# First layer of an edge network in fp32 on two 64-row halves of the array, and more second-layer features in rounded pieces

**Profile.** How to read it: one execution, slowest core, us unless ns; L and a number is a source line. 1 busy time by engine, 2 the same in 40 slices (tenths; PEclk the granted TensorE clock), 3 DMA queues, 4 the chain that set the end, 5 groups by cost and what they waited for, 6 DMA issues and landing times.

```text
span 2211.0 us, 38948 instructions
## 1 busy us (share of the span) xinstructions
PE 2167.2 (98%) x12104; PEld 1914.4 (87%) x12104; DVE 2097.5 (95%) x4152; ACT 1592.7 (72%) x3112; POOL 1676.8 (76%) x1679
## 2 busy tenths in 40 slices
PE   4999999999999999999999999999999999999997
PEld 3888888888888888888888888888888888888886
DVE  7999999999999999999999999999999999999996
ACT  7677777777777777777777777777777777777774
POOL 7777777777777777777777777777777777777774
PEclk8999999999999999999999999999999999999999
DMA  9555555545555555455555555555445545545552
GB/s 319 167 154 152 156 157 153 157 156 156 155 160 152 159 156 157 151 160 155 155 154 152 163 157 154 151 158 163 151 152 162 160 151 154 157 153 161 151 160 68
DMA packets 136360, 349.31 MB, mean 158 GB/s; under 512 B 32018, under 2 KB 58324, under 8 KB 136148
## 3 DMA queue, kind: packets, MB, share of 16 engines
q0 software_dynamic: 77376, 211.39, 32.6%
q1 hardware_dynamic: 58772, 135.37, 18.8%
HBM read 333.82 MB, written 12.82 MB: 157 GB/s over the span
## 4 chain that ended last, share of the span: by engine, by line
PE 95%; DVE 2%; POOL 1%; issue 1%; ACT 1%; DMA 0%; SPq 0%; DVEq 0%; ACTq 0%
PE bank L856 31%; PE bank L872 17%; PE bank L850 9%; PE bank L852 8%; PE bank L854 8%; PE bank L828 8%; PE bank L829 8%; PE bank L889 2%; PE bank L903 2%; POOL x_sba L374 1%; PE bank L879 1%; DVE bank L694 1%; PE bank L896 1%; DVE mhl L704 0%; ACT ha L353 0%
## 5 line engine op out<-in xcount | busy, mean ns | idle before, releaser
L585 POOL DMA_INDIRECT hx<-gather_table,sidx x1612 | 1638.3, 1016 | 494.4 <-issue 448.8
L856 PE MATMUL bank<-wc,hf 128*128 128x256 f32 x3224 | 957.9, 378 | 0.0
L850 PE MATMUL bank<-wcr,hh 128*128 128x256 f32 x1612 | 706.6, 438 | 0.0
L694 DVE SCALAR_TENSOR_TENSOR bank<-bank,gt,hx 128x256 f32<-128x256 f32 x1612 | 676.4, 482 | 12.6 <-PE bank L856 12.4
L602 ACT COPY bank<-c 128x512 f32<-128x512 f32 x802 | 444.8, 587 | 183.8 <-DVE mhl L704 183.8
L704 DVE SCALAR_TENSOR_TENSOR mhl<-bank,mhl 128x512 fp32r<-128x512 f32 x806 | 517.3, 683 | 24.1 <-ACT mhl L609 18.2
L595 ACT ACTIVATE hh<-bank 128x512 fp32r<-128x512 f32 x403 | 241.0, 598 | 388.3 <-PE bank L829 386.0
L856 PEld LDWEIGHTS bank<-wc,hf 128*128 128x128 f32 x3224 | 492.0, 188 | 0.0
L609 ACT ACTIVATE mhl<-bank 128x512 fp32r<-128x512 f32 x806 | 449.1, 607 | 19.7 <-DVE bank L694 16.7
L852 PE MATMUL bank<-wcr,hh 128*128 128x256 f32 x1612 | 452.1, 280 | 0.0
L854 PE MATMUL bank<-wcr,hl 128*128 128x256 f32 x1612 | 450.4, 279 | 0.0
(11 more groups left out here) (103 smaller groups left out, 1225.5 us busy)
## 6 DMA issues: line engine op xcount, KB each, us to landing
raw<-in_attr_m SPq DMA_DIRECT2D x202, 512.0 KB, 3.7
hx<-gather_table,sidx POOLq DMA_INDIRECT x1612, 2.9
x_sba<-in_x SPq DMA_DIRECT2D x12, 512.0 KB, 8.8
gather_table<-x_sba SPq DMA_DIRECT2D x12, 512.0 KB, 7.9
xt<-in_x SPq DMA_DIRECT2D x48, 128.0 KB
out<-xt SPq DMA_DIRECT2D x48, 128.0 KB
dst_i<-in_dst_m SPq DMA_DIRECT2D x1, 805.5 KB
sidx<-in_src_m SPq DMA_DIRECT2D x1, 805.5 KB
```

What stands on the lines that cost most here:

```text
L585: eng.indirect_dma_start(out=hx[:, u % NX, j, :], out_offset=None, in_=tables, in_offset=bass.IndirectOffsetOnAxis(ap=sidx[:, t:t + 1], ax ...
L694: last = eng.scalar_tensor_tensor(out=b, in0=b, scalar=gt[:, t:t + 1], in1=hx[:, u % NX, 2 * q + j, :], op0=ALU.mult, op1=ALU.add)
L850: eng.matmul(o, hh[:, u % 2, e0:e0 + P], wcr[:, 0, :], start=False, stop=False, skip_group_check=seeded)
L856: last = eng.matmul(o, hf[:, u % 2, e0:e0 + P], wc[:, 1, :], start=False, stop=(j == 1), skip_group_check=seeded)
```

**Starting point.**

| what | value |
|---|---|
| median of 3 runs | 2214.6 us (2212.91 to 2218.81) |
| the profiled execution, its span | 2212.75 us, 2211.0 us |
| granted TensorE clock, mean | 0.994 |
| TensorE matmul busy | 2167.2 us (98%) |
| VectorE busy | 2097.5 us (95%) |
| ScalarE busy | 1592.7 us (72%) |
| GpSimd busy | 1676.8 us (76%), 448.8 us more put down to issue |
| chain that ended last | PE 95%, DVE 2%, POOL 1%, issue 1%, ACT 1% |
| VectorE `hl` from PSUM, 128x512 | 403 times, mean 682 ns |
| VectorE `mhl`, 128x512 | 806 times, mean 683 ns |
| ScalarE `hh`, 128x512 | 403 times, mean 598 ns |
| ScalarE `rhi`, 128x512 | 403 times, mean 635 ns |

**Task.**

```python
e = relu(raw @ W_e1.T + b_e1) @ W_e2.T + b_e2      # raw: E x 64, hidden: 256
gated = e * (clip(edge_attr[:, 0:1], 0, 1) + 0.01)
edge_emb = gated @ W_le.T + b_le
msg = relu(h[src] + edge_emb)                       # h = relu(layernorm(x))
aggr = segment_sum(msg, dst, 6250)
g = (h + aggr) @ W_g1.T + b_g1
out = x + relu(layernorm(g) * ln_g + ln_b) @ W_g2.T + b_g2
```

**Change tried.** The raw values are no longer rounded. They are laid out so that partitions 0 to 63 hold the 64 values of 256 edges and partitions 64 to 127 those of the next 256. The first layer takes four fp32 matmuls per unit, each on 64 partitions and 256 edges; the two halves write different PSUM banks. One activation reads both banks for 128 features and adds the bias. In units with u % 3 != 2, both feature groups are held in two rounded pieces, and each tile takes six fp32r matmuls and none in fp32; in the other units only the first group is, as before. `hl` is now made from `hf` and `hh` in SBUF, so `hf` is also made for the first group.

```diff
+                def pieces(u):
+                    return 1 if u % 3 == 2 else 2
+                def split(u):
+                    return sum(pieces(v) for v in range(u))
+                def feature(k):
+                    return pair[:, :, D * k:D * k + D]        # pair holds bank 0 and bank 1
+                def halves(tile):
+                    return tile.rearrange("p (h n) -> p h n", h=2)
...
                     def hidden_high(u):
-                        eng.wait_ge(r_l1, 2 * u + 1)
-                        eng.activation(hh[:, u % 2, :], LA[0][:, :], ACT.Relu).then_inc(r_hh, 1)
-                        eng.wait_ge(r_l1, 2 * u + 2)
-                        eng.activation(hf[:, u % 2, :], LA[1][:, :], ACT.Relu).then_inc(r_hf, 1)
+                        eng.wait_ge(r_l1, u + 1)
+                        for k in range(2):
+                            if k < pieces(u):
+                                eng.activation(halves(hh[:, u % 2, k, :]), feature(k), ACT.Relu, bias=b1[:, k:k + 1]).then_inc(r_hh, 1)
+                            eng.activation(halves(hf[:, u % 2, k, :]), feature(k), ACT.Relu, bias=b1[:, k:k + 1]).then_inc(r_hf, 1)
...
-                        if u + 4 < UNITS:
-                            raw_high(eng, u + 4)
...
                     def hidden_low(u):
-                        eng.wait_ge(r_hh, u + 1)
-                        eng.scalar_tensor_tensor(out=hl[:, u % 2, :], in0=LA[0][:, :], scalar=0.0,
-                                                 in1=hh[:, u % 2, :].bitcast(F32),
-                                                 op0=ALU.max, op1=ALU.subtract).then_inc(r_hl, 1)
+                        for k in range(pieces(u)):
+                            eng.wait_ge(r_hh, split(u) + k + 1)
+                            eng.wait_ge(r_hf, 2 * u + k + 1)
+                            eng.tensor_tensor(hl[:, u % 2, k, :], hf[:, u % 2, k, :], hh[:, u % 2, k, :].bitcast(F32),
+                                              ALU.subtract).then_inc(r_hl, 1)
...
-                        if u + 3 < UNITS:
-                            raw_low(eng, u + 3)
...
                     def first_layer(u):
+                        if u >= 1:
+                            eng.wait_ge(r_hf, 2 * u)
                         for k in range(2):
-                            if u >= 1:
-                                eng.wait_ge(r_hf if k else r_hl, u)
-                            eng.matmul(LA[k][:, :], w1r[:, 0, k * P:k * P + P], rhi[:, u % NM, :], start=True, stop=False)
-                            eng.matmul(LA[k][:, :], w1r[:, 1, k * P:k * P + P], rlo[:, u % NM, :],
-                                       start=False, stop=True).then_inc(r_l1, 1)
+                            for h in range(2):
+                                last = eng.matmul(LA[h][:, D * k:D * k + D], w1[F * h:F * h + F, k * P:k * P + P],
+                                                  part(u)[F * h:F * h + F], start=True, stop=True)
+                        last.then_inc(r_l1, 1)
...
-                                last = eng.matmul(o, hf[:, u % 2, e0:e0 + P], wc[:, 1, :],
-                                                  start=False, stop=(j == 1), skip_group_check=seeded)
+                                for k in range(pieces(u)):
+                                    eng.matmul(o, hh[:, u % 2, k, e0:e0 + P], wcr[:, 0, k, :], start=False, stop=False,
+                                               skip_group_check=seeded)
+                                    eng.matmul(o, hh[:, u % 2, k, e0:e0 + P], wcr[:, 1, k, :], start=False, stop=False,
+                                               skip_group_check=seeded)
+                                    last = eng.matmul(o, hl[:, u % 2, k, e0:e0 + P], wcr[:, 0, k, :], start=False,
+                                                      stop=(j == 1 and k == 1), skip_group_check=seeded)
+                                if pieces(u) == 1:
+                                    last = eng.matmul(o, hf[:, u % 2, 1, e0:e0 + P], wc[:, 1, :],
+                                                      start=False, stop=(j == 1), skip_group_check=seeded)
```

More of the change, by code:

```diff
@@ L34 @@
 LEAD = 3
-NM = 4
 FUSE = 7
-SPLIT = 9
 EDGES = 1
@@ L48, with gnn @@
 NODE_GROUPS = [(4 * g, min(4, NT - 4 * g)) for g in range((NT + 3) // 4)]
-def gnn(nc, x, src, dst, src_m, dst_m, pol_m, pol, first, attrT, attr_m, W_e1T, b_e1, b_e1r, W_e2, b_e2, W_leT, b_le,
+def gnn(nc, x, src, dst, src_m, dst_m, pol_m, pol, first, attrT, attr_m, W_e1T, b_e1, W_e2, b_e2, W_leT, b_le,
         W_g1T, b_g1, ln_g, ln_b, W_g2T, b_g2, out):
@@ L62, in sem @@
             return c.enter_context(nc.semaphore(name))
-        bank = [ctx.enter_context(nc.psum_tensor(f"bank{i}", [P, 512], F32)) for i in range(8)]
+        pair = ctx.enter_context(nc.psum_tensor("pair", [P, 2, 512], F32))
+        bank = [pair[:, 0, :], pair[:, 1, :]]
+        bank += [ctx.enter_context(nc.psum_tensor(f"bank{i}", [P, 512], F32)) for i in range(2, 8)]
         ident = sb("ident", [P, P])
@@ L69, in gnn @@
         w1 = sb("w1", [P, D])
-        w1r = sb("w1r", [P, 2, D], F32R)
-        wcr = sb("wcr", [P, 2, D], F32R)
+        wcr = sb("wcr", [P, 2, 2, D], F32R)
         c2r = sb("c2r", [P, D], F32R)
@@ L97, in setup @@
             wle = sb("wle", [P, 2, D], F32, c)
-            btmp = sb("btmp", [P, D], F32, c)
-            btmr = sb("btmr", [P, D], F32R, c)
             bg1 = sb("bg1", [1, D], F32, c)
@@ L120, in setup @@
                 (w1[0:F, :], W_e1T), (w1[F:P, :], W_e1T),
-                (btmp[0:1, :], b_e1r[None, :]), (btmp[32:33, :], b_e1r[None, :]),
                 (b1[:, :], b_e1),
@@ L155, in gpsimd @@
                 eng.memset(g2r[:, :].bitcast(F32), 0.0).then_inc(s_m, 1)
-                eng.memset(w1r[:, 1, :].bitcast(F32), 0.0).then_inc(s_m, 1)
                 eng.iota(iota_i[:, :], pattern=[[1, P]], base=0, channel_multiplier=0).then_inc(s_io, 1)
@@ L159, in gpsimd @@
                 eng.wait_ge(s_z, 3)
-                eng.wait_ge(s_m, 6)
+                eng.wait_ge(s_m, 5)
                 eng.wait_ge(s_io, 2)
@@ L189, in vector @@
                 yield
[L190 to L200, removed]
                 eng.wait_ge(s_c, 1)
@@ L205, in vector @@
                 eng.tensor_copy(c2r[0:1, :], c2[0:1, :])
-                link(eng, eng.tensor_copy(wcr[:, 0, :], wc[:, 0, :]))
+                link(eng, eng.tensor_copy(wcr[:, 0, :, :], wc[:, :, :]))
                 eng.tensor_tensor(c2r[32:33, :], c2[0:1, :], c2r[0:1, :].bitcast(F32), ALU.subtract)
-                eng.tensor_tensor(wcr[:, 1, :], wc[:, 0, :], wcr[:, 0, :].bitcast(F32),
+                eng.tensor_tensor(wcr[:, 1, :, :], wc[:, :, :], wcr[:, 0, :, :].bitcast(F32),
                                   ALU.subtract).then_inc(s_wt, 1)
@@ L401, in gnn @@
         r_load = [sem(f"r_load{i}") for i in range(NR)]
-        r_one = sem("r_one")
-        r_rh = sem("r_rh")
-        r_rl = sem("r_rl")
         r_l1 = sem("r_l1")
@@ L407, in gnn @@
         early = ExitStack()
-        raw = sb("raw", [P, NR, 1024], F32, early)
-        rhi = sb("rhi", [P, NM, 512], F32R, early)
-        rlo = sb("rlo", [P, NM, 512], F32R, early)
+        raw = sb("raw", [P, NR, 512], F32, early)
         def part(u):
-            return raw[:, (u // 2) % NR, 512 * (u % 2):512 * (u % 2) + 512]
+            return raw[:, (u // 2) % NR, 256 * (u % 2):256 * (u % 2) + 256]
         def loaded(eng, u):
@@ L419, in load_raw @@
             eng.dma_start(raw[:, n % NR, :], attr_m[n, :, :]).then_inc(r_load[n % NR], 16)
[L421 to L431, removed]
         def nodes_again():
@@ L475, in edge_path @@
                     b = nodes(c, "a", s_o1, s_oa, 0, cx)
-                hh = sb("hh", [P, 2, 512], F32R, c)
-                hl = sb("hl", [P, 2, 512], F32R, c)
-                hf = sb("hf", [P, 2, 512], F32, c)
+                hh = sb("hh", [P, 2, 2, 512], F32R, c)
+                hl = sb("hl", [P, 2, 2, 512], F32R, c)
+                hf = sb("hf", [P, 2, 2, 512], F32, c)
                 oh = sb("oh", [P, 3, 4, P], F32R, c)
@@ L557, in _ @@
                     for n in range(NR, (UNITS + 1) // 2):
-                        eng.wait_ge(r_rl, 2 * (n - NR) + 2)
+                        eng.wait_ge(r_l1, 2 * (n - NR) + 2)
                         load_raw(eng, n)
@@ L636, in _ @@
                     for g in b["scalar"](eng):
-                        if g == SPLIT:
-                            for u in range(2):
-                                raw_high(eng, u)
+                        pass
                     eng.wait_ge(s_o1, 16 * FIRST)
+                    eng.wait_ge(a["s_w"], a["n_w"])
                     hidden_high(0)
-                    raw_high(eng, 2)
-                    raw_high(eng, 3)
                     hidden_high(1)
-                    eng.wait_ge(s_wt, 2)
+                    eng.wait_ge(s_wt, 1)
                     for u in range(UNITS):
@@ L749, in finish @@
```

(33 more changed lines are left out.)

**Forecast.** It took TensorE, 98% busy, as the bound: 403 units of 5.29 us are 2130 us, plus about 80 us head and tail. A new shared limit of 5.2 us saves about 30 us, giving 2185 us, range 2125 to 2245.

**Outcome.** Change in run time: +3.0%.

The changed kernel takes 2281.24 us (median of 8 runs, 2280.28 to 2282.31) against 2214.46 us before. The ratio is 1.0301, with a 95% interval of 1.029 to 1.0313: 67 us more.

A forecast was written before the change was run, and what follows sets the result against it.

The forecast's parts named there:

- the ring: ScalarE and VectorE: hidden activations, hl, message and seed hang on each other in a longer chain, about 5.2 us per unit.
- Second layer: TensorE, two-piece units: six fp32r matmuls take 0.70 to 0.72 us per tile, saving 0.28 us per unit, 0.19 averaged.
- First layer: TensorE: four fp32 matmuls of 0.42 us, 0.85 us with overlapping halves, plus 0.1 for layout; no gain on 1.12 us.
- allowance of 0.1 us for changing the array's layout: TensorE's first layer: 0.1 us allowed for changing the array's layout, on top of 0.85 us of matmuls.
- TensorE's 5.1 us per unit: All TensorE work of a unit after the change: about 5.1 us, against 5.29 us per unit before.
- The rival with halves that do not overlap: First layer 1.7 us, unit 5.85 us, about 2430 us; no chance of its own, any slower outcome had 0.24.
- ScalarE's free time before the seed: ScalarE: its free 0.45 us before the seed was to shrink, as the chain up to the seed gets longer.
- GpSimd: GpSimd's gathers: 1.25 to 1.3 us apart, needing 5.0 to 5.15 us per unit.

**Why the prediction was wrong.**

It said 2185 us (range 2125 to 2245), 1.3% faster, as its likeliest case; the kernel became 3% slower, 2281.2 us against 2214.5 us.

**The main cause**, the larger of two that lie close together, is what it costs TensorE to change between matmuls on 128 rows and on 64 and back, once each way in every unit: 0.40 us of about 5.3 us. With one feature group in pieces in every unit, as before, the 64-row first layer made the kernel 2344.6 us; the same fp32 columns and passes over all 128 rows took 2198.0 us (that kernel leaves out keeping the two halves of the edges apart). Of the 0.40 us between them per unit, 0.09 us lies ahead of the stage and about 0.3 us in and behind it, where TensorE's first weight loads show 0.33 us of idle time without a semaphore, against 0.03 us with 128 rows. It is paid per change and not per matmul: with the four 64-row matmuls issued twice, the stage grew by 0.86 us only, the time of two fp32 matmuls. With the loop between ScalarE and VectorE shortened, so that TensorE alone sets the pace, the changed kernel still took 2261.8 us, 49 us more than the kernel before.

**The second cause** is that loop (the ring), which takes 5.5 us in a two-piece unit. With the first layer over 128 rows in the changed kernel, so without the layout change, the kernel still took 2257.4 us, 45 us more than the kernel before. Either cause alone would have made the kernel slower.

The page TensorEngine Tiling (Array Packing) of the Trainium skill, section Key Properties, says that a change of tiling mode drains TensorE. The traces agree: the idle time before the weight loads stands at both changes, and 0.40 us per unit is the price of a way in and out.

**Second layer: right.** The prediction had six fp32r matmuls per tile saving 0.28 us in a two-piece unit against three fp32r and one fp32. With the first layer over 128 rows, the second layer took 3.14 us with one piece and 2.81 us with two: 0.33 us less in two of three units, 0.22 us on average.

**First layer: right mechanism, one term mis-sized, by enough for the wrong sign.** The forecast had the two halves overlap in 0.85 us, and they do: four more 64-row matmuls cost 0.85 us per unit. Its allowance of 0.1 us for changing the array's layout, for which it gave no row, was four times too small. This is the first step that failed. With 0.40 us in its place, TensorE's 5.1 us per unit become 5.4, above the 5.29 of before, and the forecast's own sum (403 units and 80 us) about 2256 us, beyond its range. The rival with halves that do not overlap, 2430 us, did not happen.

**ScalarE and VectorE: the right ring, 0.3 us too short.** This is the second step that failed. The prediction said that hidden activations, `hl`, messages and the seed (the constant that ScalarE copies into PSUM ahead of the second layer) hang on each other in a chain of about 5.2 us. In a two-piece unit the loop takes 5.5 us, in a one-piece unit 4.8 us, before node and window work. The forecast gave no terms for the 5.2 us, so the one that it mis-sized cannot be named; the traces show what grew. Back-to-back hidden activations start 0.57 to 0.59 us apart in the changed kernel and started 0.49 us apart before, which over four of them is about 0.3 us. They take 686 ns each, not 598. No run here separates their bias operand from their second PSUM bank; a square root of one column takes 324 ns with a bias and 203 ns without, so the bias alone can be worth it. The page ScalarE: Activation LUTs of the Trainium skill, section What ACT_TABLE_LOAD costs, gives about 93 ns for each bias or scale read from a pointer operand; the 88 ns between 598 and 686 ns agree.

One step had the wrong sign: ScalarE's free time before the seed, 0.45 us before, was to shrink. It grew to about 1.0 us: ScalarE reaches the seed that much before VectorE has made both halves of `mhl` (the rest of the messages), for which the seed waits, and this wait is part of the loop.

**The 67 us do not divide into two shares.** With the seeds waiting for one half of `mhl` each, which shortens the ring and leaves TensorE's work alone, the changed kernel became 19 us faster (2261.8 us). What is left is TensorE's: its stages need 5.01 us in a two-piece unit and 5.34 us in a one-piece unit, against 5.00 before, so 0.12 us on average, 50 us in 403 units. In two-piece units the cheaper second layer pays for the layout change and no more; in every third unit nothing does. With the first layer over all 128 rows and the ring as it was, it became 24 us faster (2257.4 us), now held by the ring. Both together gave 58 us (2222.8 us), and then the gathers, which need 5.23 us per unit, held it for part of the time. So even with both relieved the two-piece kernel was no faster than the kernel before.

**GpSimd.** The forecast's 5.0 to 5.15 us per unit for gathers was a little low: 5.20 to 5.23 us where they were pressed. It played no part in the outcome, as VectorE waited for no gather in the changed kernel between 500 and 1500 us. But in the fastest kernel, with one piece and 128 rows, GpSimd spent 994 of 1000 us on gathers and their issue, so 5.2 us per unit is near the end of what this pipeline can give, whatever TensorE saves.

**What to carry to other kernels.**

Price a row-packed stage by its way in and out, not only by its matmuls: here a round trip cost 0.40 us, nearly half as much as the 0.85 us of work inside. A packed stage has to save more than that per round trip, so put as much packed work as possible behind one change. When a kernel runs four engines near 5.2 us per unit, price the loops between engines and not only each engine's sum. Relieve one limit at a time, then both: here 24 and 19 us apart and 58 us together showed two limits side by side.

**What the runs showed that was not expected.**

- A stage's time from start to start can mislead at its borders. The segment sum, whose instructions did not change, takes 1.04 us behind the 64-row layer in place of 0.93 us; but behind an fp32 layer over 128 rows it takes 1.12 us, so this growth is no measure of the layout change. First layer and segment sum together are: 2.10 us on 64 rows, 1.79 us on 128.
- 0.09 us of the layout change falls on the second layer ahead of it (3.23 against 3.14 us).
- An fp32 first layer over 128 rows, two matmuls of 256 columns, is slightly cheaper for TensorE than four fp32r matmuls of 512 columns were: 4.94 us per one-piece unit against 5.00 us. It is a probe and not a replacement, as it sums the products of the two halves.
- A hidden activation grew from 598 to 686 ns with the same number of elements.
- Each relief exposed the next limit within 2%: TensorE and the ring at 2262 and 2257 us, then 2223 us with waits for gathers.
